# First self attention of a two-layer decoder: causal masking moved from TensorE products to a GpSimd selection, and three low weight parts moved from GpSimd to VectorE

## The chip, the cores and the metric

The kernel runs on the 8 cores of one Trainium2 chip. Each core computes one 128-row tile of the output from a whole copy of its batch's input; the cores exchange nothing. The metric is device microseconds of the slowest core. Three runs of the kernel before took 706.89, 709.8 and 751.08 us, median 709.8 us.

## The reference, cut to what matters

The reference is a decoder of two layers on x of 2 x 512 x 512. Each layer has a self attention, a cross attention and a mixture of experts. Only the first self attention is touched:

```python
q = apply_rope((x @ wq).reshape(B, S, 16, 32))
k = apply_rope((x @ wk).reshape(B, S, 16, 32))
v = (x @ wv).reshape(B, S, 16, 32)
scores = einsum('bqhd,bkhd->bhqk', q, k) / sqrt(32)
scores = scores + triu(full((S, S), -inf), k=1)      # a query sees no later key
attn = softmax(scores, axis=-1)
out = einsum('bhqk,bkhd->bqhd', attn, v).reshape(B, S, E)
x = x + out @ wo
```

## The kernel before, in words

**Stages.** The program is one block for each engine: A0 (first self attention), X0 (first cross attention, linear), F0 (first mixture), A1, X1, F1. Every engine works through its own list in the order in which it is written, and waits on semaphores; nothing reorders it. All large products are float32 in three passes: a value is split into a high part (`split_hi`) and a low part (`split_lo`, raw minus high), and high*high, high*low, low*high are summed (`product`, L459). The low part of a weight chunk is made on GpSimd or on VectorE; `lo_sem` names the semaphore, and by it the engine. A chunk's raw data may be overwritten by the next load (`load_chunk`) only when both parts are made.

**The first self attention (A0).** The 16 heads go in 8 pairs x = 0..7. For each pair there are two score passes. The first pass (`a0_pe_max`, L756 and L757) makes scores with queries on the partitions; a product of the identity with `mask_qk` adds -1e30 above the diagonal; VectorE takes row maxima (`a0_dve_max`, L839) and turns them to minus the maximum in two parts (`a0_dve_minus`, L845 and L847); TensorE transposes them (`a0_pe_turn`, L765); ScalarE copies them to the row tile MR (L918), and SyncE stores them by DMA as extra rows of QS (`a0_rows_sp`, L721). The second pass (`a0_pe_scores`, L778) makes the transposed scores, keys on the partitions, already less the maximum, in six steps `STEPS0`: four of one head (512 or 384 queries) and two of both heads (2x256 and 2x128). A product of the identity with `mask_kq` (L779) adds -1e30 to the 128x128 diagonal block of each head. ScalarE takes the exponential of a step into one of eight slots of PB and frees the PSUM bank (L930). TensorE multiplies with the values (`a0_pe_values`, L790), and it waits for that freed bank.

**Order on TensorE.** `a0_pe` writes the order by hand. At step (x, n) it issues the scores of (x, n), then the values of three steps earlier (`LAG` = 3; steps 0 and 2 are held back and go with 1 and 3), then the maxima of pair x + 2, and at n = 1 the transpose for x + 1. So at step (x + 1, 2) it issues the scores of (x + 1, 2) and then the values of (x, 5).

**After a pair.** ScalarE copies the values' sums and the denominators to AO (`a0_act_sums`, L864). For each two pairs, a group gx = 0..3, VectorE takes reciprocals in four parts (`a0_dve_norm`, L876), GpSimd multiplies (`a0_pool_norm`, L882), ScalarE makes the high part (`a0_act_hi`, L892; for gx = 0 and 1 at n = 2 of pairs 4 and 6, behind that step's exponential; for gx = 2 behind the last exponential and the last of the sums of pair 6), and GpSimd makes the low part (L884), for which it waits. TensorE then makes the first two context chunks of X0 (48 products) and after that the output product of A0, which needs the low part of gx = 3.

**GpSimd before.** `a0_pool` holds the low parts of the chunks A0o, X0k and X0v and the four norms, nothing else. VectorE makes the high parts of these chunks at the ends of pairs -1, 1 and 3.

**SyncE.** `a0_sp` writes one order for stacks of heads (`a0_stack_sp`, L707 to L713), maximum rows (L721), weight loads (L392), context tiles (L1219) and zeroing of a buffer in DRAM (L739). The load of X0q waits for the low part of X0k, and everything behind it in the queue waits too.

Of the kernel before, what the change touches and what calls it, by code (L numbers as in the profile page):

```python
# [22 lines left out]
P = 128  # L23
F32, F32R, BF16, U32 = mybir.dt.float32, mybir.dt.float32r, mybir.dt.bfloat16, mybir.dt.uint32
ALU, ACT, AX = mybir.AluOpType, mybir.ActivationFunctionType, mybir.AxisListType
# [5 lines left out]
KB = D // P  # L31
# [77 lines left out]
def decoder(nc, a, out, counts):  # L109
    with ExitStack() as ctx:  # L110
# [15 lines left out]
        QS = sbuf("QS", [P, 8, 512], F32R)  # L126
        KS = sbuf("KS", [P, 8, 512], F32R)
# [9 lines left out]
        identb = sbuf("identb", [P, P], BF16)  # L137
        mask_qk = sbuf("mask_qk", [P, P], BF16)
        mask_kq = sbuf("mask_kq", [P, P], BF16)
# [99 lines left out]
        def mark(name, key, by=1):  # L239
            counts.mark(name, key, by)  # L240
            return sem(name), by

        def when(name, key):
            return sem(name), counts.value(name, key)
# [41 lines left out]
        def freed(key):  # L286
            return when(f"freed{bank_of[key]}", key)
# [66 lines left out]
        ON_SCALAR = ("X1k", "X1v", "X1ki", "A1kv", "A1q0", "A1q1", "X1vi", "A1o0", "A1o1")  # L354
# [7 lines left out]
            return when(hi_sem(chunk), chunk)  # L362

        def lo_sem(chunk):
            on_vector = chunk.startswith(("F0", "F1")) or chunk == "X1q" or chunk in ON_SCALAR
            return "w_lo_v" if on_vector and chunk not in ON_POOL else "w_lo"

        def by_index(chunk):
# [75 lines left out]
        def split_lo(eng, chunk, part=None, hi_whole=False):  # L444
            n, cols = blocks_of(chunk), columns(part)
            eng.wait_ge(*when(hi_sem(chunk), chunk if part is None or hi_whole else (chunk, part)))
            dst, hi = slot_view(chunk)[:, 1, 0:n, cols], slot_view(chunk)[:, 0, 0:n, cols].bitcast(F32)
            eng.tensor_tensor(dst, raw_place(chunk)[1][:, :, cols], hi, ALU.subtract).then_inc(  # L448
                *split_mark(lo_sem(chunk), chunk, part))
# [118 lines left out]
        NX = NH // 2  # L568
# [3 lines left out]
        STEPS0 = [(0, (0,)), (0, (1,)), (1, (0,)), (1, (1,)), (2, (0, 1)), (3, (0, 1))]  # L572
# [4 lines left out]
        N0 = len(STEPS0)  # L577

        def slot(x, jj):
            return x % 4 * 2 + jj  # L580

        def pb_slot(x, n):
            return PB[:, (x * N0 + n) % 8, :]
# [14 lines left out]
        def rope(n, i):  # L598

            if n % 2 == 0:  # L600
                return PB[:, i, :]
            return NB[:, i - 6, :] if i >= 6 else vflat[:, (i - 2) * 512:(i - 1) * 512]
# [19 lines left out]
        def a0_qkv_dve(v):  # L622
            cos, sin = PB[:, 0, :], PB[:, 1, :]
            v.wait_ge(*when("rope0_in", 0))

            def lo(n):

                T, mp = PAIRS0[n]
                for h in range(2):
                    m = SRC0.index((T, 2 * mp + h))  # L630
                    v.wait_ge(*when("rope_hi", m))
                    v.tensor_tensor(SRC[:, m % 4, 1, :], rope(n, 6 + h), SRC[:, m % 4, 0, :].bitcast(F32),
                                    ALU.subtract).then_inc(*mark("src_lo", m))

            for n, (T, mp) in enumerate(PAIRS0):
                if n > 1:

                    v.wait_ge(*when("rope_sum", 2 * (n - 2) + 1))
                for h, (c, s_) in enumerate(((2, 4), (5, 3))):
                    key = ("A0", T, 2 * mp + h)  # L640
                    v.wait_ge(*filled(key))
                    v.tensor_tensor(rope(n, c), bank(key), cos, ALU.mult)
                    v.tensor_tensor(rope(n, s_), bank(key), sin, ALU.mult).then_inc(*frees(key))
                if n:
                    lo(n - 1)
                if n == 0:
                    split_hi(v, "A0v")
                    router_split(v)
            lo(len(PAIRS0) - 1)

            v.memset(V0[:, :, :, 32:64], 1.0).then_inc(*mark("v0_ones", 0))

        def a0_qkv_pool(pool):
            for n, (T, mp) in enumerate(PAIRS0):
                for h in range(2):
                    pool.wait_ge(*freed(("A0", T, 2 * mp + h)))
                if n > 1:

                    pool.wait_ge(*when("src_lo", 2 * (n - 2) + 1))
                pool.tensor_tensor(rope(n, 6), rope(n, 2), rope(n, 3), ALU.subtract).then_inc(*mark("rope_sum", 2 * n))  # L660
                pool.tensor_tensor(rope(n, 7), rope(n, 4), rope(n, 5), ALU.add).then_inc(*mark("rope_sum", 2 * n + 1))
                if n == 0:
                    split_lo(pool, "A0v")

        def a0_qkv_act(act):
            for n in range(len(SRC0)):
                act.wait_ge(*when("rope_sum", n))
                if n >= 4:

                    act.wait_ge(*when(f"src_stored{n % 4}", n - 4))  # L670
                act.activation(SRC[:, n % 4, 0, :], rope(n // 2, 6 + n % 2), ACT.Copy).then_inc(*mark("rope_hi", n))
            act.wait_ge(*when("v0_ones", 0))
            for t in range(NT - 1):
                a0_act_v(act, t)
# [93 lines left out]
        def a0_pe_scores(pe, x, n):  # L768

            kt, heads = STEPS0[n]  # L770
            if n == 0:
                pe.wait_ge(*when(f"mrow{x % 4}", x))
            key = ("A0", "s", x, n)
            ps = open_bank(pe, key, (2, 3, 6, 7))
            k, q = slice(kt * P, (kt + 1) * P), slice(kt * P, S)
            for jj in heads:
                cols = score_cols(n, jj)
                pe.matmul(ps[:, cols], KS[:, slot(x, jj), k], QS[:, slot(x, jj), q], start=True, stop=False)  # L778
                ins = pe.matmul(ps[:, cols.start:cols.start + P], identb[:], mask_kq[:], start=False, stop=True)  # L779
            ins.then_inc(*fills(key))  # L780

        def a0_pe_values(pe, x, n):

            kt, heads = STEPS0[n]
            key = ("A0", "acc", x)
            if n == 0:
                open_bank(pe, key, (4, 5))
            pe.wait_ge(*freed(("A0", "s", x, n)))
            for jj in heads:
                ins = pe.matmul(bank(key)[64 * jj:64 * jj + 64, kt * P:S], V0[:, kt, 2 * x + jj, :],  # L790
                                pb_slot(x, n)[:, score_cols(n, jj)], start=kt == 0, stop=kt == NT - 1)
            ins.then_inc(*mark("pv", (x, n)))
# [38 lines left out]
        def a0_dve_max(v, x, i, heads):  # L831
            key = ("A0", "max", x, i, heads)
            v.wait_ge(*filled(key))
            n = (i + 1) * P
            if len(heads) == 2:
                src, dst = bank(key).rearrange("p (j c) -> p j c", j=2)[:, :, 0:n], nmx[:, x % 4, i, :]
            else:
                src, dst = bank(key)[:, 0:n], nmx[:, x % 4, i, heads[0]:heads[0] + 1]
            v.tensor_reduce(dst, src, AX.X, ALU.max).then_inc(*frees(key))  # L839
# [38 lines left out]
        def a0_pool_norm(pool, gx):  # L878

            o, r = EV[gx % 2]  # L880
            pool.wait_ge(*when("a0_rcp", (gx, RCP_PARTS - 1)))
            pool.tensor_tensor(o, o, r, ALU.mult).then_inc(*mark("att", gx))  # L882
            pool.wait_ge(*when("att_hi", gx))
            pool.tensor_tensor(XT[:, 1, gx, 0:S], o, XT[:, 0, gx, 0:S].bitcast(F32), ALU.subtract).then_inc(  # L884
                *mark("att_lo", gx))
# [8 lines left out]
        def a0_dve(v):  # L894
            for x in range(-2, NX + 1):
                for n, (i, heads) in enumerate(MAXES0):
                    if x + 2 < NX:
                        a0_dve_max(v, x + 2, i, heads)
                    if x >= 3 and x % 2 and n < RCP_PARTS:
                        a0_dve_norm(v, (x - 3) // 2, n)  # L900
                if x + 2 < NX:
                    a0_dve_minus(v, x + 2)
                if x in (-1, 1, 3):
                    split_hi(v, {-1: "A0o", 1: "X0k", 3: "X0v"}[x])
                if x == NX - 2:
                    x0_dve_context(v, 0)
                    x0_dve_context(v, 1)
            for part in range(RCP_PARTS):
                a0_dve_norm(v, NX // 2 - 1, part)

        def a0_act(act):
# [27 lines left out]
            a0_act_sums(act, NX - 1)  # L939
            a0_act_hi(act, NX // 2 - 1)  # L940

        def a0_pool(pool):
            split_lo(pool, "A0o")
            split_lo(pool, "X0k")
            a0_pool_norm(pool, 0)
            split_lo(pool, "X0v")
            for gx in range(1, NX // 2):
                a0_pool_norm(pool, gx)


        def x0_pe_context(pe, c):
# [2193 lines left out]
```

## Time and profile before

| | |
|---|---|
| profiled execution | 708.81 us, slowest core 6, its span 707.1 us |
| spans of the eight cores | 702.1, 694.8, 694.7, 701.9, 698.3, 704.2, 707.1, 700.5 us |
| TensorE matmul busy, core 6 | 631.8 us, 89% of the span |
| VectorE, ScalarE, GpSimd busy | 510.1, 350.9 and 181.3 us |
| mean granted TensorE clock, core 6 | 0.944 of full |
| paired steps of A0 on core 6 | first scores 63.26 us, end of the last values 145.8 us |

"Busy" is the time with at least one instruction in the engine; matmul ends are modelled, and neighbouring matmuls overlap in the records, so a start-to-start distance tells more than a duration. A time in brackets behind a row is how long the engine was idle before it, with what ended the wait.

### The profile page before, as it was taken

The page shows a single profiled execution, that of the slowest core. Times are in us where ns is not written, and L with a number is a line of the kernel's source. Part 1 is how long each engine was busy: PE and PEld are TensorE (multiplying, and loading weights), DVE is VectorE, ACT ScalarE, POOL GpSimd, SP SyncE. Part 2 cuts the span into 40 slices and gives each one's busy share as a digit, 9 for nine tenths or more (in the row PEclk, how much of TensorE's full clock was granted, in tenths as well). Part 3 has the DMA queues.
Part 4 walks back from the last instruction along what each step waited for, and adds up shares of the span by engine and source line. Part 5 has one row for each costly group of instructions (what it writes and reads, how often), then busy time and mean ns, then how long its engine had stood idle before and what let it go on. Part 6 is the DMA issues. An engine that isn't in the chain of part 4 may idle for free.

```text
span 707.1 us, 9565 instructions; the slowest of 8 cores (694.7 to 707.1 us)
## 1 busy us (share of the span) xinstructions
PE 631.8 (89%) x3321; PEld 476.0 (67%) x3330; DVE 510.1 (72%) x830; ACT 350.9 (50%) x516; POOL 181.3 (26%) x143
## 2 busy tenths in 40 slices
PE   7978987999999978686999899978879999999998
PEld 3855443577887866465887777766856766677676
DVE  6895463565636877856999889988875666885594
ACT  6022363650222524354886767772534752764572
POOL 5752033131314211600001324407200001763000
PEclk8997797899999999898999999999987999999999
DMA  7468769411205033589999999984522229771642
GB/s 214 120 189 251 178 180 269 137 58 57 76 0 149 16 133 102 202 243 315 326 333 331 319 341 332 324 302 120 202 113 60 60 90 249 213 224 37 262 150 74
DMA packets 51159, 130.01 MB, mean 184 GB/s; under 512 B 6616, under 2 KB 26616, under 8 KB 41640
## 3 DMA queue, kind: packets, MB, share of 16 engines
q1 hardware_dynamic: 44792, 99.51, 46.3%
q0 software_dynamic: 4304, 26.22, 11.3%
q10 hardware_dynamic: 2016, 3.67, 1.4%
q8 instruction: 27, 0.44, 0.3%
q14 instruction: 20, 0.16, 0.1%
HBM read 110.84 MB, written 18.35 MB: 183 GB/s over the span
## 4 chain that ended last, share of the span: by engine, by line
PE 46%; DVE 17%; DMA 15%; issue 11%; POOL 5%; ACT 3%; SPq 3%; ACTq 0%; POOLq 0%; DVEq 0%
PE PSUM L459 29%; DMA RAW<-weights_in 6%; DVE WR L448 3%; DMA QS<-MR 3%; PE PSUM L476 3%; PE PSUM L790 2%; DMA ROW<-weights_in 2%; POOL f_rows_in L1456 2%; DMA ROW<-weights_in,more_i 2%; DVE XT L486 2%; DMA RAW<-weights_in,more_i 1%; PE PSUM L756 1%; DVE WR L434 1%; PE PSUM L2282 1%; PE PSUM L778 1%
## 5 line engine op out<-in xcount | busy, mean ns | idle before, releaser
L459 PE MATMUL PSUM<-WR,XT 128*128 128x512 f32 (+1 forms) x744 | 182.2, 397 | 12.7 <-DVE XT L486 11.4
L459 PEld LDWEIGHTS PSUM<-WR,XT 128*128 128x128 f32 x744 | 139.2, 196 | 44.2 <-issue 15.7
L459 PE MATMUL PSUM<-WR,SRC 128*128 128x512 f32 x336 | 82.7, 399 | 0.0
L448 POOL TENSOR_TENSOR WR<-RAW,WR 128x2048 fp32r<-128x2048 f32 (+1 forms) x18 | 57.9, 3231 | 65.7 <-DVE WR L434 65.4
L459 PEld LDWEIGHTS PSUM<-WR,SRC 128*128 128x128 f32 x336 | 62.7, 191 | 13.6 <-issue 1.0
L839 DVE TENSOR_REDUCE nmx<-PSUM 128x1 f32<-128x384 f32 (+3 forms) x48 | 28.1, 598 | 37.9 <-PE PSUM L757 37.3
L448 DVE TENSOR_TENSOR WR<-RAW,WR 128x2048 fp32r<-128x2048 f32 (+1 forms) x24 | 48.8, 2052 | 1.7 <-ACT WR L441 1.6
L441 ACT ACTIVATE WR<-RAW 128x2048 fp32r<-128x2048 f32 x20 | 38.2, 1912 | 18.4 <-DMA RAW<-weights_in 10.1
L476 PE MATMUL PSUM<-ident,PB 128*128 128x128 f32 x252 | 36.0, 276 | 12.5 <-ACT PB L542 6.2
L481 ACT ACTIVATE XT<-PSUM 128x512 fp32r<-128x512 f32 x49 | 27.7, 595 | 38.9 <-PE PSUM L476 38.5
L459 PE MATMUL PSUM<-KS,XT 128*128 128x512 f32 x168 | 41.0, 393 | 1.6 <-DVE XT L486 1.6
L476 PEld LDWEIGHTS PSUM<-ident,PB 128*128 128x128 f32 x252 | 28.7, 141 | 19.4 <-DVE PB L527 5.5
L459 PE MATMUL PSUM<-XT,WR 128*128 128x512 f32 (+1 forms) x192 | 39.6, 365 | 0.0
L930 ACT ACTIVATE PB<-PSUM 128x512 f32<-128x512 f32 (+2 forms) x48 | 24.4, 521 | 30.0 <-PE PSUM L779 29.8
L550 POOL TENSOR_TENSOR rs<-rs,small 128x1 f32<-128x1 f32 x18 | 13.0, 724 | 101.1 <-DVE rs L521 91.2
L486 DVE TENSOR_TENSOR XT<-PSUM,XT 128x512 fp32r<-128x512 f32 x49 | 32.2, 683 | 7.0 <-ACT XT L481 6.9
L459 PEld LDWEIGHTS PSUM<-KS,XT 128*128 128x128 f32 x168 | 31.0, 188 | 8.8 <-issue 2.6
L459 PEld LDWEIGHTS PSUM<-XT,WR 128*128 128x128 f32 x192 | 32.9, 190 | 5.8 <-issue 0.3
L778 PE MATMUL PSUM<-QS,KS 128*128 128x512 f32 (+3 forms) x64 | 25.4, 435 | 9.6 <-DMA QS<-MR 9.5
L756 PE MATMUL PSUM<-KS,QS 128*128 128x128 f32 (+3 forms) x64 | 26.3, 461 | 6.5 <-DMA KS<-k_hl 5.7
L756 PEld LDWEIGHTS PSUM<-KS,QS 128*128 128x128 f32 x64 | 15.0, 237 | 21.5 <-issue 13.9
L1169 ACT ACTIVATE PB<-PB 128x512 f32<-128x512 f32 x12 | 7.6, 631 | 43.9 <-DVE PB L1064 43.9
(351 smaller groups left out, 1312.1 us busy)
## 6 DMA issues: line engine op xcount, KB each, us to landing
RAW<-weights_in SPq DMA_DIRECT2D x35, 1024.0 KB, 8.1
Q<-weights_in SPq DMA_DIRECT2D x6, 1024.0 KB, 8.3
AO<-weights_in SPq DMA_DIRECT2D x5, 1024.0 KB
CT<-ctxT_in SPq DMA_DIRECT2D x17, 256.0 KB, 4.4
ROW<-weights_in SPq DMA_DIRECT2D x4, 1024.0 KB, 10.2
f_rows_in<-idle_rows SPq DMA_DIRECT2D x2, 1920.0 KB, 13.8
QS<-f_rows_in SPq DMA_DIRECT2D x15, 256.0 KB, 10.3
k_hl<-SRC SPq DMA_DIRECT2D x14, 256.0 KB, 3.4
```

Source lines behind the costliest of these rows:

```text
L441: act.activation(slot_view(chunk)[:, 0, 0:blocks_of(chunk)], raw_place(chunk)[1], ACT.Copy).then_inc(*split_mark(hi_sem(chunk), chunk, None))
L448: eng.tensor_tensor(dst, raw_place(chunk)[1][:, :, cols], hi, ALU.subtract).then_inc(*split_mark(lo_sem(chunk), chunk, part))
L459: ins = pe.matmul(dst, lhs(l, kb), rhs(r, kb), start=first and kb == 0 and n == 0, stop=last and kb == blocks - 1 and n == 2)
L476: ins = pe.transpose(ps[:, g * P:(g + 1) * P], src[:, g * P:(g + 1) * P], ident[:])
L481: act.activation(dst, grid(bank(key)), ACT.Copy).then_inc(*mark("hi", key))
L486: v.tensor_tensor(dst, grid(bank(key)), hi.bitcast(F32), ALU.subtract).then_inc(*frees(key))
L756: pe.matmul(ps[:, first:first + n], QS[:, slot(x, jj), i * P:n], KS[:, slot(x, jj), 0:n], start=True, stop=False)
L778: pe.matmul(ps[:, cols], KS[:, slot(x, jj), k], QS[:, slot(x, jj), q], start=True, stop=False)
L790: ins = pe.matmul(bank(key)[64 * jj:64 * jj + 64, kt * P:S], V0[:, kt, 2 * x + jj, :], pb_slot(x, n)[:, score_cols(n, jj)], start=kt == 0, ...
L839: v.tensor_reduce(dst, src, AX.X, ALU.max).then_inc(*frees(key))
L930: act.activation(score_rows(n, pb_slot(x, n)), score_rows(n, bank(key)), ACT.Exp, scale=A0_SCALE).then_inc(*frees(key))
L1456: pool.indirect_dma_start(XD, bass.IndirectOffsetOnAxis(ap=spot_i[:, n:n + 1], axis=0), PB[:, 4 + t, :], None).then_inc(*mark("rows_sent", ...
```

## The change

It does four things. (1) The `mask_kq` products (L779, 64 of them) are gone: `a0_pe_scores` issues the score product alone. The products with `mask_qk` in the maximum pass stay. (2) A new function `a0_pool_causal` puts zeros, on GpSimd, into the part of PB above the diagonal after the exponential, one instruction for each of the 48 steps: 128 columns for a one-head step, 2x128 columns for a two-head step. The values wait for it instead of for the freed bank. (3) `a0_pool` runs these 48 in the order of the steps, with the norms of gx = 0, 1, 2 put behind step 4 of pairs 3, 5, 7 (so ahead of step 5), and gx = 3 at the end. (4) The low parts of A0o, X0k and X0v are made on VectorE, in four column parts of 128x512 elements each, between the maxima of pairs 0, 2 and 4. The semaphore `rope_sum` gets the name `a0_step`, and the selections count on it too.

```diff
-            on_vector = chunk.startswith(("F0", "F1")) or chunk == "X1q" or chunk in ON_SCALAR
+            on_vector = chunk.startswith(("F0", "F1")) or chunk in ("A0o", "X0k", "X0v") or chunk == "X1q" or chunk in ON_SCALAR
...
-                pe.matmul(ps[:, cols], KS[:, slot(x, jj), k], QS[:, slot(x, jj), q], start=True, stop=False)
-                ins = pe.matmul(ps[:, cols.start:cols.start + P], identb[:], mask_kq[:], start=False, stop=True)
+                ins = pe.matmul(ps[:, cols], KS[:, slot(x, jj), k], QS[:, slot(x, jj), q], start=True, stop=True)
...
-            pe.wait_ge(*freed(("A0", "s", x, n)))
+            pe.wait_ge(*when("a0_step", ("causal", x, n)))
...
+                    if n < KB and x in (0, 2, 4):
+                        split_lo(v, {0: "A0o", 2: "X0k", 4: "X0v"}[x], n, hi_whole=True)
...
+        def a0_pool_causal(pool, x, n):
+
+            kt, heads = STEPS0[n]
+            diagonal = pb_slot(x, n)[:, kt * P:kt * P + P]
+            pattern = [[1, P]]
+            if len(heads) == 2:
+                diagonal, pattern = pb_slot(x, n).rearrange("p (j c) -> p j c", j=2)[:, :, 0:P], [[0, 2], [1, P]]
+            pool.wait_ge(*freed(("A0", "s", x, n)))
+            pool.affine_select(out=diagonal, in_=diagonal, compare_op=ALU.is_ge, fill=0.0, base=0, pattern=pattern,
+                               channel_multiplier=-1).then_inc(*mark("a0_step", ("causal", x, n)))
+
         def a0_pool(pool):
-            split_lo(pool, "A0o")
-            split_lo(pool, "X0k")
-            a0_pool_norm(pool, 0)
-            split_lo(pool, "X0v")
-            for gx in range(1, NX // 2):
-                a0_pool_norm(pool, gx)
+            for x in range(NX):
+                for n in range(N0):
+                    a0_pool_causal(pool, x, n)
+                    if n == 4 and x >= 3 and x % 2:
+                        a0_pool_norm(pool, (x - 3) // 2)
+            a0_pool_norm(pool, NX // 2 - 1)
```

## Rows read from the trace of the kernel before

**Rows 1.** All cores: span and mean granted TensorE clock.

```profile
core 0: 702.1 us, clock 0.939
...
core 6: 707.1 us, clock 0.944
```

**Rows 2.** Chain of waits, core 6: start us, us, engine and line.

```profile
88.60 4.55 POOL WR L448
93.22 0.36 SPq L392
...
99.76 5.54 DMA QS<-MR
...
111.42 8.96 DMA QS<-MR
...
145.35 0.44 PE PSUM L790 x4
145.79 22.02 PE PSUM L459 x96
```

**Rows 3.** Window, us, busy of PE, PEld, DVE, ACT, POOL, clock, DMA share, GB/s.

```profile
63.00:146.00 83.00, 71.38 (x383) 38.62 (x383) 42.93 (x73) 44.79 (x86) 19.93 (x8) 0.86 0.73 188
...
134.00:146.00 12.00, 11.91 (x75) 6.04 (x75) 5.47 (x8) 10.98 (x23) 2.56 (x2) 1.00 0.33 95
```

**Rows 4.** Groups by form, core 6, 60 to 200 us: busy us, mean ns.

```profile
L779 PE MATMUL PSUM<-mask_kq,identb 128*128 128x128 bf16 x64 | 15.2, 243 | 0.0
...
L1051 DVE TENSOR_TENSOR SRC<-CT,SRC 128x512 fp32r<-128x512 f32 x8 | 5.5, 693 | 0.3
```

**Rows 5.** TensorE timeline, core 6: start us, us, line, form, idle before.

```profile
105.35 0.68 PE L778 MATMUL PSUM<-QS,KS 128*128 128x512 f32 x1 [3.04 <-DMA QS<-MR]
...
108.86 0.26 PE L779 MATMUL PSUM<-mask_kq,identb 128*128 128x128 bf16 x1
...
120.43 0.79 PE L778 MATMUL PSUM<-QS,KS 128*128 128x512 f32 x1 [5.27 <-DMA QS<-MR]
...
128.88 0.33 PE L757 MATMUL PSUM<-mask_qk,identb 128*128 128x128 bf16 x1
...
135.62 0.44 PE L790 MATMUL PSUM<-PB,VB 128*64 128x128 f32 x4
...
143.45 0.33 PE L778 MATMUL PSUM<-QS,KS 128*128 128x128 f32 x1
143.61 0.23 PE L779 MATMUL PSUM<-mask_kq,identb 128*128 128x128 bf16 x1
143.65 0.30 PE L778 MATMUL PSUM<-QS,KS 128*128 128x128 f32 x1
```

**Rows 6.** ScalarE timeline, core 6: the high parts of gx = 1 and 2.

```profile
136.34 0.61 ACT L892 ACTIVATE XT<-AO 128x512 fp32r<-128x512 f32 x1
...
145.93 0.63 ACT L892 ACTIVATE XT<-AO 128x512 fp32r<-128x512 f32 x1
```

**Rows 7.** GpSimd timeline, core 6: selections, and low parts of gx = 1, 2, 3.

```profile
3.54 0.29 POOL L2984 TENSOR_SCALAR_AFFINE_SELECT mask_kq<-mask_kq 128x128 bf16<-128x128 bf16 x1
...
137.03 1.29 POOL L884 TENSOR_TENSOR XT<-AO,XT 128x512 fp32r<-128x512 f32 x1 [3.74 <-ACT XT L892]
...
146.64 1.30 POOL L884 TENSOR_TENSOR XT<-AO,XT 128x512 fp32r<-128x512 f32 x1 [1.04 <-ACT XT L892]
...
154.59 1.43 POOL L884 TENSOR_TENSOR XT<-AO,XT 128x512 fp32r<-128x512 f32 x1 [0.74 <-ACT XT L892]
...
156.51 0.35 POOL L1321 TENSOR_SCALAR_AFFINE_SELECT mask_qk<-mask_qk 128x128 bf16<-128x128 bf16 x1
```

**Rows 8.** TensorE timeline, core 0: the waits ahead of pairs 4 and 5.

```profile
104.16 0.80 PE L778 MATMUL PSUM<-QS,KS 128*128 128x512 f32 x1 [1.97 <-DMA QS<-MR]
...
110.74 0.42 PE L778 MATMUL PSUM<-QS,KS 128*128 128x384 f32 x1
...
116.08 0.50 PE L778 MATMUL PSUM<-QS,KS 128*128 128x512 f32 x1 [0.69 <-DMA QS<-MR]
```

More of the change, by code:

```diff
@@ L636, in a0_qkv_dve @@
                 if n > 1:
-                    v.wait_ge(*when("rope_sum", 2 * (n - 2) + 1))
+                    v.wait_ge(*when("a0_step", 2 * (n - 2) + 1))
                 for h, (c, s_) in enumerate(((2, 4), (5, 3))):
@@ L659, in a0_qkv_pool @@
                     pool.wait_ge(*when("src_lo", 2 * (n - 2) + 1))
-                pool.tensor_tensor(rope(n, 6), rope(n, 2), rope(n, 3), ALU.subtract).then_inc(*mark("rope_sum", 2 * n))
-                pool.tensor_tensor(rope(n, 7), rope(n, 4), rope(n, 5), ALU.add).then_inc(*mark("rope_sum", 2 * n + 1))
+                pool.tensor_tensor(rope(n, 6), rope(n, 2), rope(n, 3), ALU.subtract).then_inc(*mark("a0_step", 2 * n))
+                pool.tensor_tensor(rope(n, 7), rope(n, 4), rope(n, 5), ALU.add).then_inc(*mark("a0_step", 2 * n + 1))
                 if n == 0:
@@ L666, in a0_qkv_act @@
             for n in range(len(SRC0)):
-                act.wait_ge(*when("rope_sum", n))
+                act.wait_ge(*when("a0_step", n))
                 if n >= 4:
```

## The prediction

> **What bounds the kernel now.** I read the spans of the cores first: they run apart by 12 us, core 6 is last, core 0 is 5 us ahead of it [rows 1]. The time is that of the last core, so the change must be followed on a core like 6 and on one like 0. The profiled execution took 708.8 us, 1.7 us more than core 6's span; the median of the three runs is 709.8, so the sum is made against 708.8 and needs no other correction.
>
> Then the window from the first scores to the last values: TensorE is busy 71.4 of 83 us, VectorE 42.9, ScalarE 44.8, GpSimd 19.9 [rows 3]. TensorE bounds the stage, but not alone. The chain of waits passes twice through maximum rows that come late by DMA: TensorE sits idle for 3.04 us before pair 4 and for 5.27 us before pair 5 [rows 2, 5]. On core 0 the same two waits are 1.97 and 0.69 us [rows 8]. Near the end the bound is another one: from 134 to 146 us ScalarE is busy for 10.98 of 12 us [rows 3]. After the stage the chain is TensorE without a break for 22 us [rows 2], so what moves the end of the values moves all that follows; I pass it on in full.
>
> **The products that go.** 64 products with 243 ns each would be 15.2 us [rows 4], but these records overlap. From start to start a score product to its mask product is 0.16 us and from there to the next score 0.04 us [rows 5]: the cheapest reading of one mask product is 0.04 us, the dearest 0.24 us. Part of the first distance is also the mask's, since its weights must be loaded; I take 0.10 us, nearer to the small distances, as these are what the array was held for, and so 6.4 us of TensorE work in all, with 2.6 and 15.2 us as the ends. The Trainium skill (TensorE: Matmul & The Clock Gate, Back-to-back issue gap) gives some 81 ns for each product of 128 columns in a steady stream; by it the work removed would be 5.2 us.
>
> Not all of that reaches the end. Pairs 0 to 3 hold half of it, and what they win is spent waiting for the rows of pair 4, unless the rows come sooner too. They come from SyncE's queue: low part of X0k (4.55 us on GpSimd), load at 93.22, then the stack of pair 6, then the rows at 99.76, landing 5.5 us later [rows 2]. The low part moves to VectorE, in four parts of 0.69 us (the nearest form, two SBUF inputs, 128x512) [rows 4] behind the first four maxima of pair 2. That finishes about where GpSimd finished, since the third and fourth maximum set the pace, and it moves with TensorE, which is about 1 us ahead by then (eight products of pair 1, some of pair 2). So 1 us of the first half gets through (0 to 3). Pairs 4 and 5 have 16 products, 1.6 us. Pairs 6 and 7 are ScalarE's, 0.5 us of 1.6. Gain: 3.1 us.
>
> **The low parts on VectorE** are 12 times 0.69 = 8.3 us more work [rows 4] on an engine with 40 us idle in this window [rows 3]. In pair 0 they push minus-the-maximum of pair 2 back by about two parts, 1.4 us, and TensorE asks for it only after waiting for the rows of pair 1; in pairs 2 and 4 each part fits between two maxima. The load of X0v moves about 3 us back and is needed some 30 us later. Cost 0; if the cover were gone, 2.8 us for each of three pairs. In SyncE's queue the load stands ahead of the next stack, whose scores are not filled much sooner: 0.
>
> **The selection itself.** GpSimd did 128x128 in 0.29 us alone and in 0.35 us later [rows 7]; I put a two-head step at 0.45 us (0.35 to 0.70, twice the dearer row). 32 times 0.32 and 16 times 0.45 are 17 us on an engine that gives up 13.6 us of low parts, so it has time. A selection adds some 0.5 us between exponential and values; the values trail the exponential by three steps and in pairs 2 to 6 start 1 to 3 us after it ends. Cost 0 there.
>
> **What stands behind what on GpSimd.** This is where I expect the loss. The norm of gx is put ahead of the selection of (x, 5), x = 3, 5, 7, and its second half waits for ScalarE's high part, which ScalarE makes only behind the exponential of (x + 1, 2). TensorE issues the scores of (x + 1, 2) and then the values of (x, 5), which now wait for that selection. Nothing is locked, but TensorE stands still for exponential, high part, low part and selection in series. For gx = 1: the high part ends at 136.34 + 0.61 = 136.95, the low part at 137.03 + 1.29 = 138.32 [rows 6, 7], the selection at 138.85. The values of (5, 5) started at 135.62 [rows 5]: 3.3 us. For gx = 2: high part to 146.56, low part 146.64 to 147.94 [rows 6, 7], selection to 148.5, against 145.35 [rows 2]: 3.15 us, in front of all of X0. ScalarE stands still too, and being full at the end [rows 3] it makes nothing good. For gx = 0 the wait is again 3.3 us, in pair 4. On core 6 it disappears in the 5.27 us in front of pair 5, whose rows are stored from a transpose issued before the wait [rows 2, 5]. On core 0 only 0.69 us are there to hide it [rows 8], 2.6 us remain. The last norm (gx = 3) moves back by as much as TensorE does and is needed only 11 us later, after 48 context products: 0.
>
> **The clock.** After the idle 3.04 us the granted clock was at 1.2 of 2.4 GHz from 105.35 to 108.86 (products 0.33 us, then 0.23) [rows 5]: 3.5 us at half speed, 1.75 us lost. After 5.27 us it was low from 120.43 to 128.9 [rows 5], 4.2 us lost. On core 0, 1.97 us idle was followed by a low stretch to 110.74, and 0.69 us by none [rows 8]. The new waits of about 3.2 us are nearest to the 3.04: 1.75 us each (0 to 4.2). The Trainium skill (same page, HAM oscillation) tells the same danger for this change: each wait between bursts of products puts the array back to half clock. The sum without this term would be 3.5 us lower, 712.
>
> **Sum.** Core 6: 3.3 + 3.15 + 2 times 1.75 = 9.95, less 3.1: +6.9 us, span 714.0, time 715.7. Core 0: 2.6 + 3.3 + 3.15 + 3 times 1.75 = 14.3, less 3.1: +11.2, span 713.3. Both kinds of core arrive together. Forecast **716 us**. By its bounds (clock 0 or full, gain up to 6 us) it runs from 709 to 722.
>
> **Rivals.**
> - *The products carry it (faster).* If the true price of a mask product is near 0.24 us, or the rows' path is shortened by most of what pairs 1 to 3 win, while late rows hide gx = 0 on every core: 64 times 0.17 = 11 us gained against 6.4 us of waits without clock loss: 704 us. It ends faster from a price of 0.10 us a product if all is passed on. For it: TensorE is at 71 of 83 us. Against it: pairs 6 and 7 are ScalarE's, and the waits at gx = 1 and 2 follow from the written order. Its far end, 15.2 us with no wait, is 694.
> - *The clock falls for long (slower).* One mechanism: each of the three waits in pairs 4, 6 and behind 7 brings a low stretch like that after 5.27 us. Price on a core like 0: 9.05 + 3 times 4.2 - 3.1 = 18.5 us, 722 on its own, and on one with core 6's start 726. It decides from the point where the idle is long enough for the stretch to outlast 6 us; core 0's 1.97 us already did this.
> - *The selection is dear.* If it costs in PB (float32, strided over two heads, beside VectorE) like other elementwise work there, 1.3 us for 128x512 as at L884 [rows 7], six for a pair become 7.8 us against a pair time of some 6 us at the end: GpSimd becomes the bound of pairs 5 to 7, about 2 us for each pair, 722 us.
> - The change does what it says: the order is fixed in the code, so I give no chance to its doing nothing.
>
> **How the numbers follow.** Forecast 0.63, products carry it 0.20, clock 0.12, dear selection 0.05. The range leaves out the lower part of the second and the upper part of the third: 704 to 725. A measurement of this kernel can tell about 2% (14 us) from no change. Faster by over 2% (below 695) is only the far end of the second case, 0.03; slower by over 2% (above 723) is most of the third and a little of the fourth, 0.13; within 2% 0.84.
>
> **What would show it.** Values of (5, 5) and (7, 5) with 3 us of idle before them, put down to a GpSimd selection; L884 of gx = 0 to 2 ending just before it; granted clock at half behind these; the products of L779 gone with 64 fewer records and a pair time in pairs 2 and 3 shorter by 0.6 to 1 us; selections at 0.3 to 0.5 us; the load of X0q still near 93 us. The forecast is wrong if the idle before (5, 5) and (7, 5) is under 1 us, if pairs 6 and 7 shorten by over 1 us each, or if the wait before pair 4 shrinks.

## The result and the profile after

The changed kernel took 722.53, 725.13, 723.01 and 723.57 us, median 723.29; the kernel before, with one more run, 709.8, 751.08, 706.89 and 712.81 us. The ratio is 1.0211, 95% interval 1.0171 to 1.0251: 2.1% slower, 15 us; whether it is more than 2% the interval leaves open. Run again on another chip it was 1.0222 (1.0137 to 1.0307). The forecast was 716 us, 1% slower: the right side and inside the range, but less than half of the size.

In some executions a pair or a die of cores runs at a lower clock whatever the kernel, so the ratios leave such executions out (of the kernel before 706.89 and 709.8 us remain), and where below a "mean span of clean cores" or only "the clean cores" stands, it is the mean over all runs of a kernel of the cores whose mean granted clock was at 0.93 or more. The kernels e1 to e4 ran on one chip, e5, e6, e7 and e9 on another, e8, e10, e11 and e12 on a third, each time with the kernel before beside them.

The spans of all cores moved up together, so the slowest is no accident of one core:

```profile
core 0: 715.5 us, clock 0.937
...
core 3: 720.8 us, clock 0.936
core 4: 720.4 us, clock 0.931
...
core 6: 716.9 us, clock 0.936
```

These answer to [rows 1]: the span of core 0 is 13 us longer than before, that of core 6 10 us. The waits of core 3 (engine and line waited for, us in total, times, longest), from 60 to 165 us:

```profile
PEld PSUM L789 <- POOL PB L951: 12.1, 8, 3.4
PE PSUM L789 <- POOL PB L951: 9.5, 4, 3.1
...
PE PSUM L778 <- DMA QS<-MR: 6.3, 2, 3.4
```

A wait that the kernel before did not have: the values (L789) on the selection (L951), 9.5 us in four pieces. TensorE's timeline of the same core, only the instructions with idle time before them, shows where the pieces are:

```profile
78.00 0.50 PE L756 MATMUL PSUM<-KS,QS 128*128 128x512 f32 x1 [0.49 <-DVE nmx L838]
...
89.53 0.79 PE L778 MATMUL PSUM<-QS,KS 128*128 128x512 f32 x1 [3.45 <-DMA QS<-MR]
...
110.29 0.79 PE L778 MATMUL PSUM<-QS,KS 128*128 128x512 f32 x1 [2.82 <-DMA QS<-MR]
120.12 0.70 PE L789 MATMUL PSUM<-PB,VB 128*64 128x128 f32 x4 [3.09 <-POOL PB L951]
140.21 0.49 PE L789 MATMUL PSUM<-PB,VB 128*64 128x128 f32 x4 [3.12 <-POOL PB L951]
150.08 0.65 PE L789 MATMUL PSUM<-PB,VB 128*64 128x256 f32 x4 [0.32 <-POOL PB L951]
153.67 0.44 PE L789 MATMUL PSUM<-PB,VB 128*64 128x128 f32 x4 [2.94 <-POOL PB L951]
```

The three long ones are the values of (3, 5), (5, 5) and (7, 5); on the other cores the same wait sums to 8.0 to 9.5 us. GpSimd's and ScalarE's timelines around the second one:

```profile
134.29 1.27 POOL L881 TENSOR_TENSOR AO<-AO 128x512 f32<-128x512 f32 x1
138.50 1.30 POOL L883 TENSOR_TENSOR XT<-AO,XT 128x512 fp32r<-128x512 f32 x1 [2.94 <-ACT XT L891]
139.72 1.19 POOL L951 TENSOR_SCALAR_AFFINE_SELECT PB<-PB 128x256 f32<-128x256 f32 x4
```

```profile
137.81 0.61 ACT L891 ACTIVATE XT<-AO 128x512 fp32r<-128x512 f32 x1
```

GpSimd ends the product of the norm at 135.56, idles 2.94 us for ScalarE's high part, ends the low part at 139.80, and then works off four selections in a row, the first of them the one that TensorE has been waiting for. The rows of the kernel before that answer to this are [rows 7]: there no selection stood behind L884.

The same core's windows (us, busy of PE, PEld, DVE, ACT, POOL; then the granted clock, DMA share, GB/s) for the whole stage answer to [rows 3]:

```profile
64.00:154.00 90.00, 68.19 (x318) 33.71 (x317) 47.42 (x85) 45.74 (x86) 23.27 (x54) 0.83 0.65 174
```

and with TensorE alone, for stretches at or behind the waits that end at 110, 120, 140 and 154 us:

```profile
110.00:115.00 5.00, 4.71 (x15) 0.50 1.05 348
...
120.00:125.00 5.00, 4.88 (x16) 0.50 1.06 328
...
140.00:145.00 5.00, 4.79 (x18) 0.66 0.62 200
...
155.00:160.00 5.00, 5.00 (x18) 0.75 0.01 2
```

On all eight cores the mean granted clock in the 8 us behind each of the three long waits is between 0.50 and 0.80.

For every kernel I took from TensorE's timeline the start of the first score product of each pair. The table has the distances to the next pair (for pair 7 to the end of the last values), the end of the last values and the start of A0's output product (behind the 48 context products), each as the mean over the eight cores of the one profiled execution. Where the mask products are gone, the trace joins the first score product of pair 7 with those before it in one row, so the split between pairs 6 and 7 is good to some 0.2 us:

| kernel | 0 | 1 | 2 | 3 | 4 | 5 | 6 | 7 | values end | output starts |
|---|---|---|---|---|---|---|---|---|---|---|
| before | 12.8 | 8.7 | 8.1 | 10.3 | 12.2 | 10.1 | 5.8 | 7.5 | 139.2 | 150.1 |
| after | 12.9 | 9.9 | 9.1 | 10.6 | 15.9 | 7.4 | 10.2 | 10.8 | 151.2 | 163.6 |
| after, again (e9) | 12.4 | 9.9 | 8.0 | 11.1 | 15.2 | 7.4 | 10.1 | 11.0 | 149.2 | 161.6 |
| e1 norm halves apart | 12.5 | 10.5 | 8.2 | 10.7 | 11.2 | 8.0 | 5.7 | 8.7 | 139.7 | 151.1 |
| e2 only the low parts | 13.0 | 10.4 | 9.2 | 9.9 | 11.2 | 10.0 | 5.8 | 7.5 | 140.8 | 151.7 |
| e3 after, masks kept | 12.6 | 10.2 | 9.6 | 10.3 | 15.3 | 8.1 | 10.1 | 11.0 | 151.1 | 163.8 |
| e4 e1, low part of A0o early | 12.5 | 9.7 | 7.4 | 11.5 | 12.0 | 8.4 | 5.4 | 8.8 | 139.6 | 150.6 |
| e7 e1, masks kept | 12.4 | 10.2 | 9.0 | 10.0 | 11.2 | 10.0 | 5.8 | 8.5 | 141.1 | 152.1 |
| e10 after, waits filled | 12.8 | 10.8 | 8.5 | 11.1 | 13.4 | 7.4 | 8.4 | 10.6 | 148.1 | 159.0 |
| e5 e4, transfers moved | 12.7 | 9.3 | 7.5 | 7.4 | 7.8 | 7.4 | 5.4 | 8.8 | 130.1 | 141.0 |
| e6 before, transfers moved | 12.5 | 8.8 | 8.1 | 8.1 | 8.1 | 8.9 | 5.8 | 7.5 | 131.3 | 142.2 |

The mean span of the eight cores grew by 15.4 us, and 13.5 of them are there when the output product starts. From there to the end it is 552 us against 550 before, and 549 in e9: the rest of the kernel gives nothing back, and the 2 us are within what two executions of one kernel differ by.

### The profile page after: what moved, and what is told of

Its sections match the earlier page's. It is cut to its first block, busy times and chain, and to the rows that moved or that the text cites. A ratio compares the mean times of both kernels' runs of the same rounds, so it can differ in the third digit from the quotient of the medians.

```text
span 720.8 us, 9503 instructions; the slowest of 8 cores (710.2 to 720.8 us)
## 1 busy us (share of the span) xinstructions
PE 631.8 (88%) x3266; PEld 473.0 (66%) x3266; DVE 514.1 (71%) x842; ACT 352.3 (49%) x516; POOL 184.0 (26%) x188
## 4 chain that ended last, share of the span: by engine, by line
PE 41%; DVE 21%; DMA 15%; issue 11%; POOL 5%; ACT 3%; SPq 2%; ACTq 0%; POOLq 0%; DVEq 0%
PE PSUM L459 23%; DMA RAW<-weights_in 7%; DVE WR L448 6%; PE PSUM L789 3%; PE PSUM L476 3%; DVE KS L448 2%; PE PSUM L756 2%; DVE XT L486 2%; DMA ROW<-weights_in 2%; POOL f_rows_in L1468 2%; DMA Q<-weights_in,more_i 2%; PE PSUM L778 2%; DMA QS<-MR 2%; DMA AO<-weights_in,more_i 2%; DMA KS<-k_hl 1%
## 5 line engine op out<-in xcount | busy, mean ns | idle before, releaser
L459 PE MATMUL PSUM<-WR,XT 128*128 128x512 f32 (+1 forms) x744 | 181.7, 396 | 13.3 <-DVE XT L486 11.8
L459 PE MATMUL PSUM<-WR,SRC 128*128 128x512 f32 x336 | 84.5, 405 | 0.0
L448 DVE TENSOR_TENSOR WR<-RAW,WR 128x2048 fp32r<-128x2048 f32 (+1 forms) x36 | 57.0, 1595 | 1.2 <-ACT WR L441 1.1
L448 POOL TENSOR_TENSOR WR<-RAW,WR 128x512 fp32r<-128x512 f32 (+1 forms) x15 | 44.3, 2971 | 31.4 <-DVE WR L434 31.1
L789 PE MATMUL PSUM<-PB,VB 128*64 128x512 f32 (+3 forms) x128 | 29.5, 545 | 9.5 <-POOL PB L951 9.5
L756 PE MATMUL PSUM<-KS,QS 128*128 128x128 f32 (+3 forms) x64 | 26.8, 468 | 11.1 <-DMA KS<-k_hl 9.7
L951 POOL TENSOR_SCALAR_AFFINE_SELECT PB<-PB 128x128 f32<-128x128 f32 (+1 forms) x48 | 15.9, 340 | 67.1 <-ACT PB L931 67.1
```

The source lines that it names most:

```text
L459: ins = pe.matmul(dst, lhs(l, kb), rhs(r, kb), start=first and kb == 0 and n == 0, stop=last and kb == blocks - 1 and n == 2)
L756: pe.matmul(ps[:, first:first + n], QS[:, slot(x, jj), i * P:n], KS[:, slot(x, jj), 0:n], start=True, stop=False)
L951: pool.affine_select(out=diagonal, in_=diagonal, compare_op=ALU.is_ge, fill=0.0, base=0, pattern=pattern, channel_multiplier=-1).then_inc( ...
```

## The experiments

**e1: the norm halves apart.** `a0_pool_norm` ends behind the multiplication; its second half, the low part, is the new function `a0_pool_low`.

```diff
                     if n == 4 and x >= 3 and x % 2:
                         a0_pool_norm(pool, (x - 3) // 2)
+                    if n == 2 and x >= 4 and x % 2 == 0:
+                        a0_pool_low(pool, x // 2 - 2)
+            a0_pool_low(pool, NX // 2 - 2)
             a0_pool_norm(pool, NX // 2 - 1)
+            a0_pool_low(pool, NX // 2 - 1)
```

> The changed kernel with one order altered: the second half of each norm (the low part on GpSimd) is put behind the selection of step 2 of the next pair (gx = 0, 1) or behind the last selection (gx = 2), not ahead of step 5. Theory 1 (the written order makes TensorE wait): the three waits of 2.9 to 3.1 us on a GpSimd selection are gone on every core, and the low clock behind them; pairs 4, 6 and 7, on average 15.9, 10.2 and 10.8 us, come to about 12, 6.5 and 8 us; the time falls by 9 to 13 us, from 723 to 710 to 714 us. Theory 2 (the array is put to half clock because the mask products no longer fill it, and the selection lies on the path by itself): the waits go but pairs stay long, the time stays within 3 us of 723.

The long waits are gone. TensorE of core 1 (all that is idle from pair 1 on):

```profile
108.42 0.80 PE L778 MATMUL PSUM<-QS,KS 128*128 128x512 f32 x1 [5.87 <-DMA QS<-MR]
139.49 0.65 PE L789 MATMUL PSUM<-PB,VB 128*64 128x256 f32 x4 [0.29 <-POOL PB L955]
141.08 0.44 PE L789 MATMUL PSUM<-PB,VB 128*64 128x128 f32 x4 [0.94 <-POOL PB L955]
```

and on GpSimd of that core the low part of gx = 1 now stands behind a selection, and waits 0.19 us for ScalarE instead of 2.94:

```profile
131.17 0.34 POOL L955 TENSOR_SCALAR_AFFINE_SELECT PB<-PB 128x128 f32<-128x128 f32 x1 [0.82 <-ACT PB L935]
131.71 1.29 POOL L887 TENSOR_TENSOR XT<-AO,XT 128x512 fp32r<-128x512 f32 x1 [0.19 <-ACT XT L895]
```

Pairs 4, 6 and 7 come to 11.2, 5.7 and 8.7 us, the output product starts at 151.1, 12.5 us sooner than after. The whole times of this set were scattered (713.2 and 714.6 us; the kernel before 705.9 to 715.6), so I go by the clean cores: 701.6 us against 699.2 of the kernel before on that chip, 2.4 us above it; the changed kernel stood 13.3 us above it (e9, another chip). Theory 1 holds: 11 of 13 us by the clean cores, or 12.5 of 13.5 at the output product, are this order. What is left of the change costs 1.0 to 2.4 us, where the forecast had a gain of 3.1.

**e2: the low parts alone.** The kernel before with the change's `lo_sem` and its three `split_lo` in `a0_dve`, and `a0_pool` cut to the norms.

> The kernel before with nothing but the low parts of A0o, X0k and X0v on VectorE, as in the change; mask products and GpSimd norms as before. Theory 1 (the late low part of A0o holds the load of X0v and so SyncE's queue): the rows of pair 2 are stored 1 to 2 us later and TensorE waits 2 to 3.5 us for them, pairs 1 and 2 grow from 16.8 us together by 3 to 4 us, the time is 2 to 4 us above the kernel before. Rival (VectorE has room, nothing is late): pairs 1 and 2 stay at 16.8 us and the time within 1 us.

Pairs 1 and 2 are 19.6 us together instead of 16.8, 2.8 us more where 3 to 4 were expected. SyncE's queue on core 3 shows why: the load of X0v (L392) goes out at 76.39 behind the last part of the low half of A0o, the stack of pair 4 follows it, and the rows of pair 2 (L721) land behind both:

```profile
75.63 0.68 DVE L448 TENSOR_TENSOR WR<-RAW,WR 128x512 fp32r<-128x512 f32 x1
```

```profile
76.39 0.36 SPq L392 DMA_DIRECT2D RAW<-weights_in x1
...
81.64 0.62 SPq L721 DMA_DIRECT2D QS<-MR x1
```

```profile
87.57 0.51 PE L778 MATMUL PSUM<-QS,KS 128*128 128x512 f32 x1 [3.15 <-DMA QS<-MR]
```

On that core of the kernel before the load went out at 71.35, the rows of pair 2 at 81.22, and no core waited for them. So the rows are issued only 0.4 us later; what is late is their landing, with the load 5.3 us ahead of them in the queue instead of 9.9. But of the 2.8 us only 1.6 are left at the start of the output product, and 0.8 on the clean cores (700.0 against 699.2): the rows of pairs 4 and 5 are waited for anyway. The mechanism stands (e4 takes this wait away again), the size at the end was under the 2 to 4 us that I expected.

**e3: the masks kept.** The changed kernel with the `mask_kq` product back behind each score product.

> The changed kernel with the 64 mask products of the score pass put back in (the selection is still made, so the masking is done twice). Theory 1 (a mask product costs the array 0.08 us at full clock): pairs that run without a wait go from 7.45 to 8.1 us; the time rises by 1 to 4 us, from 723 to 724 to 727 us, as part of it hides in waits. Theory 2 (the mask products kept the clock up): the granted clock from 60 us to the end of the values rises from 0.83 toward 0.91 and the time does not rise or falls below 721 us.

Pair 5, which runs without a wait, goes from 7.4 to 8.1 us: 0.08 us for each product. The granted clock of the stage was 0.83 to 0.91 by core; in the two executions without the products it was 0.79 to 0.84 (after) and 0.79 to 0.92 (e9), so whether the products lift it stays open. The output product starts at 163.8 against 163.6 and 161.6, so at the end of the stage the 64 products cost 0 to 2 us; the ratio to the kernel before was 1.0125 (1.0051 to 1.0198), the clean cores 11.8 us above it, against 13.3 with the products gone (e9, another chip). I can't tell these two apart: no gain from removing 0.65 us a pair is seen here.

**e4: e1 with the low part of A0o early.**

```diff
-                    if n < KB and x in (0, 2, 4):
+                    if n < KB and x in (2, 4):
...
                     split_hi(v, {-1: "A0o", 1: "X0k", 3: "X0v"}[x])
+                    if x == -1:
+                        split_lo(v, "A0o")
```

> The kernel of the first run of this set, with the low part of A0o made whole on VectorE right behind its high part, before the maxima of pair 2. Theory 1: the load of X0v goes out near 70 us, the wait of 2 to 3.5 us ahead of pair 2 is gone, pairs 1 and 2 come to 15.5 to 16.5 us together, and the time is 2 to 4 us below that run, 706 to 711 us, and so even with or just below the kernel before. Rival: if the wait ahead of pair 2 comes from the DMA traffic alone, it stays and the time equals that of the first run.

The wait ahead of pair 2 is gone on all cores (pair 2: 7.4 us). The gain is given back: pair 3 starts 1.8 us earlier than in e1, pair 4 1.1 us, pair 5 0.3 us and pair 6 not at all (means of the cores). The mean wait ahead of pair 4 is 3.9 us against 2.8, ahead of pair 5 1.5 against 0.7. The output product starts at 150.6 against 151.1, clean cores 701.0 against 701.6, where 2 to 4 us were expected. On core 3:

```profile
106.64 0.79 PE L778 MATMUL PSUM<-QS,KS 128*128 128x512 f32 x1 [5.96 <-DMA QS<-MR]
```

That is the piece missing in my first account: up to pair 5 it is mostly the rows that set the pace and not TensorE's own work, so neither faster pairs nor earlier ones count for much.

**e7: e1 with the masks kept.**

> The first kernel of the first set (norm halves apart) with the 64 mask products put back in. Theory 1 (0.08 us a product at full clock, part of it lost in waits for rows): the end of the values and the mean span of undisturbed cores lie 0 to 3 us above those of that kernel (139.7 and 701.6 us). Theory 2 (the products keep the clock up): they lie below.

710.3 us, ratio 1.0021 (0.9971 to 1.0072): the change with only its mask products and its order undone is even with the kernel before. Output product at 152.1 against 151.1 without the products; clean cores 0.7 us above the kernel before, against 2.4 in e1 on another chip. The two measures disagree in sign, so what the products cost in this surrounding is between -2 and +1 us, and neither theory is decided.

**e9: the changed kernel again**, no edit.

> The changed kernel once more, on the same chip as the others. If the three waits on GpSimd are the cause, the waits of 2.9 to 3.1 us stand on all eight cores here too and the mean span of undisturbed cores is 12 to 15 us above the kernel before; the run with the mask products kept (711 us on undisturbed cores) lies within 3 us of it.

724.5 us, ratio 1.0222 (1.0137 to 1.0307), clean cores 13.3 us above the kernel before. The three waits are there again on every core (2.9 to 3.1 us, the last one 2.0 us on two cores).

**e10: the waits filled.** TensorE issues 12 products of zeros into the open accumulation ahead of the three waits.

```diff
+            if n == N0 - 1 and x in (3, 5, 7):
+                for _ in range(12):
+                    pe.matmul(bank(key)[0:64, 0:S], idle_rows[:, 0:64], idle_rows[:, 0:S], start=False, stop=False)
             pe.wait_ge(*when("a0_step", ("causal", x, n)))
```

> The changed kernel, with 12 products of zeros (64 x 512 columns, added to the open accumulation, so that the result stays) issued by TensorE ahead of each of its three long waits for GpSimd. The waits stay, the array is busy in them. Theory (part of the cost is the clock that falls behind each wait): the granted clock behind the three waits stays at full, pair 6 comes from 10.1 to 8.7 to 9.3 us and the output product starts 1.3 us sooner behind the last values; the time falls by 2 to 6 us from 723. Rival (the waits alone are the cost, or the filling pushes the values back): the time stays within 1 us or rises.

718.0 us, ratio 1.0133 (1.0085 to 1.0181). The values come no sooner: 12 products take 2.8 us, and the wait left is the rest of the 3.1:

```profile
131.45 0.44 PE L792 MATMUL PSUM<-PB,VB 128*64 128x128 f32 x4 [0.41 <-POOL PB L954]
```

But behind it the array stays at 2.4 GHz (core 6, the stretches around the second and third wait; the granted clock is the last column but two):

```profile
130.00:135.00 5.00, 4.59 (x24) 1.00 0.70 222
143.00:148.00 5.00, 4.63 (x23) 1.00 0.01 3
```

In the 8 us behind each wait the mean granted clock is 1.00, where the changed kernel had 0.50 to 0.80. Pair 6 is 8.4 us instead of 10.1, the 48 context products 10.9 instead of 12.4, pair 4 13.4 instead of 15.2 (e9) or 15.9 (after). These sum to 5.0 to 5.7 us, and the clean cores moved by 5.5 (7.8 above the kernel before, against 13.3 in e9). So of the loss some 5.5 us are the clock, and the 8 us that stay go with the waits, which are still 3 us each.

**e5 and e6: the transfers moved**, on top of e4 and on top of the kernel before.

```diff
-                if x in (-1, 0, 2, 5):
-                    load_chunk(sp, {-1: "X0k", 0: "X0v", 2: "X0q", 5: "X0g"}[x])
+                if x in (-1, 0, 6, 7):
+                    load_chunk(sp, {-1: "X0k", 0: "X0v", 6: "X0q", 7: "X0g"}[x])
...
-                for name in {3: ("bg", "k_b"), 4: ("v_b", "wk"), 6: ("gam", "ki_b")}.get(x, ()):
+                for name in {5: ("bg", "k_b"), 6: ("v_b", "wk"), 7: ("gam", "ki_b")}.get(x, ()):
...
-                if x in (3, 4):
-                    half = slice(256 * (x - 3), 256 * (x - 2))
+                if x in (6, 7):
+                    half = slice(256 * (x - 6), 256 * (x - 5))
```

> The kernel of the fourth run before (norm halves apart, low part of A0o early) with SyncE's bulk transfers moved behind the pairs: the load of X0q from pair 2 to 6, that of X0g from 5 to 7, the three pairs of bias rows and the two halves of the zeroing from 3..6 to 5..7. Theory 1 (what is left in front of pairs 4 and 5 is the DMA traffic ahead of the maximum rows, so that whatever TensorE wins before is given back there): the waits of 3.4 to 6 us ahead of pair 4 and of up to 1.4 us ahead of pair 5 go, pairs 3 and 4, 10.5 and 12.1 us before, come to 7.4 to 8.5 us each, and the time falls by 5 to 10 us, to 5 to 8 us below the kernel before. Rival (the rows are late because SyncE issues them late behind the stacks): the waits shrink by under 2 us.

> The kernel before with the same bulk transfers moved and nothing else. Theory 1: its waits ahead of pairs 4 and 5 go as well, pairs 3 and 4 come to 8.1 us and the time is 4 to 7 us below the kernel before; the former run stays 2 to 4 us under this one, since only there is the saving of the mask products (0.65 us for each pair) worth something. Rival: the two are equal, and the mask products are worth nothing even without waits for rows.

e5 took 698.9 us, ratio 0.9868 (0.9807 to 0.9929), e6 702.5 us, ratio 0.9932 (0.9899 to 0.9964). In both the waits ahead of pairs 4 and 5 are gone; pairs 2 to 4 are 7.4 to 7.8 us in e5 and 8.1 in e6. TensorE of core 3 in e5 has, from pair 2 on, only these:

```profile
105.47 0.60 PE L765 MATMUL PSUM<-ident,MS 128*4 128x128 f32 x4 [0.17 <-DVE nmx L838]
129.39 0.65 PE L789 MATMUL PSUM<-PB,VB 128*64 128x256 f32 x4 [0.29 <-POOL PB L957]
130.98 0.44 PE L789 MATMUL PSUM<-PB,VB 128*64 128x128 f32 x4 [0.94 <-POOL PB L957]
```

(The expectation of e5 names 10.5 and 12.1 us for pairs 3 and 4 of e4; they are 11.5 and 12.0.) The late rows came from the bulk transfers in front of them: on core 3 the rows of pair 4 go out at 98.02 in the kernel before and at 99.00 in e6, no earlier, and yet they are no longer waited for. Which of the moved transfers it was, no run separates.

**e11, e12 and e8: the best versions again.** e11 is e5, e12 is e6, and e8 is e5 with the product of gx = 2 behind the last selection and its high part behind the last sums.

> The version with norm halves apart, low part of A0o early and the transfers moved, once more, to set it against the kernel before with the transfers moved alone: 1.0 to 1.6% under the kernel before. If the mask products are worth 0.65 us a pair where nothing else waits, it lies 2 to 4 us under that kernel; if nothing, the two are equal.

> The kernel before with the transfers moved, once more: 0.5 to 1.0% under the kernel before, and 2 to 4 us above the former run, by the same theory.

> The version with the transfers moved (698.9 us, 1.3% under the kernel before), and the product of gx = 2 put behind the last selection on GpSimd, its high part behind the last sums on ScalarE. Theory (of the 1.2 us that TensorE waits for GpSimd before the last values, 0.94 us are the product of gx = 2 ahead of the selection): the wait of 0.94 us shrinks to 0.3 to 0.5 us, pair 7 from 8.8 to 8.1 to 8.4 us, the time falls by 0.3 to 1 us. Rival: the last norms get late and the output product of A0 waits for them, the time rises by up to 1.5 us.

e11: 701.0 us, ratio 0.9892 (0.9854 to 0.9930). e12: 706.4 us, ratio 0.9959 (0.9924 to 0.9994). e8: 705.3 us, ratio 0.9933 (0.9907 to 0.9960). So the change, with its order mended and the transfers out of its way, is 0.6 to 0.7% better than the kernel before with the transfers moved, twice: 3.6 us (e5 against e6) and 5.4 us (e11 against e12) by the medians, and 1.4 and 2.6 us by the clean cores (691.6 to 693.0, 694.3 to 696.9). Set against each other directly, the runs of e11 and e12 differ by 4.7 us with an interval of some 2 us to either side, so the saving is real, if small. In e8 the last wait shrank as expected (core 3, where e5 had 0.94),

```profile
128.72 0.44 PE L789 MATMUL PSUM<-PB,VB 128*64 128x128 f32 x4 [0.36 <-POOL PB L957]
```

and pair 7 from 8.8 to 8.3 us, but the time rose (705.3 against 701.0 us, clean cores 695.0 against 694.3). It is not what the rival said: the output product starts 11.0 us behind the last values in both, at 141.6 and 141.7 us. Why the time rose stays open. The version to keep is e5: 1.1 to 1.3% faster than the kernel before.

## Why the prediction was right or wrong

- **The order on GpSimd: right.** 3.3 and 3.15 us were forecast for (5, 5) and (7, 5); they are 3.12 and 2.94. The mechanism is the one written down, and e1 removes it.
- **The gain of the mask products: the step that failed most.** 3.1 us were to reach the end, and in the changed kernel none of it can be made out (e3, e7: what the products cost there lies between -2 and +2 us). The price of a product, 0.10 us, was nearly right (0.08 at full clock by pairs 5 and 3; the 81 ns of the Trainium skill, TensorE: Matmul & The Clock Gate, Back-to-back issue gap, are nearer still). What failed is the pass-through: up to pair 5 the rows are late by DMA traffic (e4, e5), and pair 6 is ScalarE's, 5.8 us with the products and 5.4 to 5.7 without. With the transfers out of the way and the order mended, the change gains 1.4 to 2.6 us in all (e5 against e6, e11 against e12).
- **The low parts at no cost: wrong in mechanism.** VectorE had the time, but SyncE's queue waited for it. The load of X0v moved back by 5.0 us on core 3, not by 3. I looked at the stack behind the load and not at the rows of pair 2 behind both, which now land behind 1 MB of X0v. It costs 2.8 us in pairs 1 and 2 and 0.8 to 1.6 at the end (e2). The low part of X0k did not end where GpSimd ended it either: the load of X0q, which was to stay near 93 us, went out at 96.1 to 99.6 us (cores 6, 0 and 3).
- **The wait of gx = 0: right for core 6, under-weighed for the rest.** The 5.27 us ahead of pair 5 [rows 5] were a real cover: in the changed kernel no core waits for these rows any more, and on core 6 pairs 4 and 5 together fell from 27.1 to 23.7 us. But the cover differs from core to core (0 to 5.5 us in the kernel before, 0.7 us in the mean of e1), and all cores show the full 3 us of the new wait. Against the same kernel with the order mended, pairs 4 and 5 grew by 4.1 us (after against e1, 23.3 and 19.2) or, with the masks kept, by 2.2 us (e3 against e7, 23.4 and 21.2), clock included. The sum for core 6 has 0 for it, that for core 0 has 4.35.
- **The selection: right.** 0.29 us for 128 columns and 0.41 for 2x128, against 0.32 and 0.45; the rival of the dear selection falls. At the very end, where values follow the exponential closely, it costs 0.29 and 0.36 us (e8; the 0.94 us of the other runs contain the product of the norm), which I had inside the wait of gx = 2.
- **The clock: right in size.** 1.75 us for each wait were taken; e10 gives 1.7 to 1.9. The rule of the Trainium skill (TensorE: Matmul & The Clock Gate, HAM oscillation), that waits between bursts put the array back to half clock, agrees for these waits (0.50 to 0.80 of full speed in the 8 us behind them). The rival of the long stretches falls: pair 6 loses 1.7 us, not 4.2.
- **The last norm: right**, it is not waited for (the context products, 12.4 us, cover it).

Set side by side, in us against the kernel before, with the means of the table:

| stretch | forecast, core 6 | forecast, core 0 | measured |
|---|---|---|---|
| ahead of pair 0 | 0 | 0 | +0.6 |
| pairs 0 to 3 | -1.0 | -1.0 | +2.6 (e9: +1.5) |
| pairs 4 and 5 | -1.6 | +2.8 | +1.0 (e9: +0.3) |
| pairs 6 and 7, context products | +9.4 | +9.4 | +9.2 (e9: +9.3) |
| the rest | 0 | 0 | +1.9 (e9: -1.3) |

Where the forecast had the GpSimd order and the clock alone, in the last pairs, it is right within 0.3 us, in part by luck: the waits are some 0.4 us shorter than forecast, and the selection of pair 7 costs some 0.3 us that the sum did not have. What it lacked lies ahead of pair 6, most of it in pairs 0 to 3, where a gain was forecast and a loss came. e1 says the same with one kernel: all that the change does beside the order was to give 3.1 us and costs 1.0 to 2.4, and the order itself costs 11 to 12.5 us, between the 9.95 of core 6 and the 14.3 of core 0.

## What to carry to other kernels

When work is put in front of an engine's queue, follow every other entry of that queue and ask which of them waits for a third engine: the second half of a norm, waiting for ScalarE, blocked a selection that took 0.41 us and cost 3 us and a clock drop each time. Idle time ahead of a DMA covers a new wait only on the cores that have it, and it also swallows gains made before it: first find what makes those rows late. When work moves to another engine, look also at what waits for its result in the DMA queue, and at everything behind that. Here moving bulk transfers behind the pairs was worth more (5.9 and 4.7 us by the clean cores, on the old kernel alone) than the change's own saving (1.4 and 2.6 us), and made that saving count.

## What the runs showed of the hardware that I had not expected

- A transfer of 8 KB of rows needs 5.5 to 9 us when a stack and loads of 1 to 2 MB stand before it in the same queue [rows 2]; with the loads moved the wait disappears (e5, e6).
- A selection on GpSimd beside VectorE mostly keeps its 0.29 us. One of 0.52 us (core 3 here, and one of 0.51 or 0.52 us at the same place on each of the other cores) starts while a VectorE subtraction with two SBUF inputs (0.68 us) is running:

```profile
98.04 0.52 POOL L951 TENSOR_SCALAR_AFFINE_SELECT PB<-PB 128x128 f32<-128x128 f32 x1 [0.46 <-ACT PB L931]
```

```profile
97.73 0.68 DVE L448 TENSOR_TENSOR WR<-RAW,WR 128x512 fp32r<-128x512 f32 x1
```

  The Trainium skill (SBUF — State Buffer, Who interferes with whom) says that such a subtraction and a GpSimd instruction that reads SBUF contend for a shared port, which is locked for one of them. The delay fits it in kind: 0.23 us, though the selection starts 0.37 us before the subtraction ends.
- Products of zeros in a wait of 3 us keep the array at 2.4 GHz behind it (e10), and that was worth some 5.5 us in three places (clean cores 7.8 us above the kernel before, against 13.3).
